# Moving the scaling of the second norm from VectorE to GpSimd in a fused RWKV and expert kernel

**Trace summary.** How to read it: one execution, slowest core, us unless ns; L and a number is a source line. 1 busy time by engine, 2 the same in 40 slices (tenths; PEclk the granted TensorE clock), 3 DMA queues, 4 the chain that set the end, 5 groups by cost and what they waited for, 6 DMA issues and landing times.

```text
span 367.8 us, 7537 instructions
## 1 busy us (share of the span) xinstructions
PE 308.0 (84%) x1767; PEld 239.1 (65%) x1768; DVE 263.7 (72%) x764; ACT 185.4 (50%) x361; POOL 156.6 (43%) x187
## 2 busy tenths in 40 slices
PE   2838767697775937898999999999999999999970
PEld 2414434363442625776888888888888888888860
DVE  3687987989899997776666665666566656577671
ACT  4357799788978563435333333333333333555540
POOL 2073001047746767765667533333333333333340
PEclk9996998858989667999999999999999999999996
DMA  7599204261167114111223314311111211344951
GB/s 237 182 245 395 103 0 66 49 120 53 51 123 149 53 36 107 56 54 57 64 83 88 96 45 113 87 44 57 43 43 43 58 44 43 99 124 140 281 165 44
DMA packets 29625, 36.22 MB, mean 98 GB/s; under 512 B 4845, under 2 KB 21905, under 8 KB 29344
## 3 DMA queue, kind: packets, MB, share of 16 engines
q1 hardware_dynamic: 22560, 18.87, 18.9%
q0 software_dynamic: 6624, 16.86, 16.7%
q10 hardware_dynamic: 416, 0.20, 0.2%
HBM read 24.27 MB, written 12.09 MB: 99 GB/s over the span
## 4 chain that ended last, share of the span: by engine, by line
PE 60%; DVE 18%; ACT 9%; issue 7%; DMA 2%; POOL 1%; SPq 0%; DVEq 0%; ACTq 0%; POOLq 0%
PE bank L715 17%; PE bank L698 8%; PE bank L699 8%; PE bank L700 8%; PE bank L707 8%; DVE bn L1009 2%; PE bank L649 2%; DVE pmax L1084 2%; PE bank L624 1%; DVE arena L1101 1%; ACT xn L808 1%; PE bank L608 1%; PE bank L544 1%; DMA wmod<-in_wmod 1%; ACT w L901 1%
## 5 line engine op out<-in xcount | busy, mean ns | idle before, releaser
L488 POOL DMA_INDIRECT choice_rows<-arena,X x71 | 70.0, 986 | 111.9 <-ACT arena L953 96.3
L715 PE MATMUL bank<-w,arena 128*128 x568 | 75.5, 276 | 1.8 <-DVE xTl L1346 1.0
L953 ACT ACTIVATE arena<-bank,X 128x128 f32<-128x128 f32 x71 | 26.1, 367 | 93.9 <-PE bank L715 93.9
L715 PEld LDWEIGHTS bank<-w,arena 128*128 128x128 f32 x568 | 69.0, 192 | 3.1 <-issue 3.0
L1344 DVE CAST xTh<-bank 128x128 fp32r<-128x128 f32 x71 | 20.7, 291 | 64.7 <-PE bank L649 63.6
L698 PE MATMUL bank<-w13h,xTh 128*128 x142 | 62.2, 438 | 1.5 <-DVE xTl L1346 1.5
L700 PE MATMUL bank<-w13h,xTl 128*128 x142 | 56.0, 394 | 0.0
L699 PE MATMUL bank<-w,xTh 128*128 x142 | 56.0, 394 | 0.0
L943 ACT ACTIVATE arena<-bank 128x512 f32<-128x512 f32 x71 | 42.3, 598 | 23.6 <-PE bank L700 23.6
L1353 DVE TENSOR_TENSOR arena<-arena,bank 128x512 f32<-128x512 f32 x71 | 48.2, 679 | 2.8 <-ACT arena L943 2.6
L707 PE MATMUL bank<-ident,arena 128*128 128x128 f32 x284 | 42.8, 273 | 1.9 <-DVE arena L1359 1.7
(11 more groups left out here) (184 smaller groups left out, 470.8 us busy)
## 6 DMA issues: line engine op xcount, KB each, us to landing
X<-expert_rows SPq DMA_DIRECT2D x71, 65.0 KB, 1.9
w13h<-in_w POOLq DMA_DIRECT2D x8, 512.0 KB, 8.2
w<-in_w POOLq DMA_DIRECT2D x8, 512.0 KB, 7.6
hrow<-choice_rows SPq DMA_DIRECT2D x7, 512.0 KB, 5.0
w<-in_w SPq DMA_DIRECT2D x1, 2048.0 KB, 12.4
out<-xs SPq DMA_DIRECT2D x7, 256.0 KB, 4.7
choice_rows<-arena,X POOLq DMA_INDIRECT x71, 2.4
expert_rows<-padrow SPq DMA_DIRECT2D x16, 65.0 KB, 7.5
```

Of the source, the lines that this page charges most:

```text
L488: pool.indirect_dma_start(y_d, bass.IndirectOffsetOnAxis(ap=X[b][:, C:C + 1].bitcast(U32), axis=0), yy[b][:], None, bounds_check=2 * TOKEN ...
L715: m = pe.matmul(pY, hhT[b % 2][:, k * P:(k + 1) * P], w2[:, bass.ds(off + k * P, P)], start=k == 0, stop=k == FB - 1)
```

**Old kernel.**

| what | value |
|---|---|
| time before, median of 3 (lowest to highest) | 369.43 us (367.88 to 370.03) |
| profiled execution: its time, its span | 369.56 us, 367.8 us |
| busy in the span | PE 84%, DVE 72%, ACT 50%, POOL 43% |
| 50 to 65 us (step 2): DVE, ACT, POOL busy | 12.01, 14.08, 1.79 us |
| 82 to 97 us (step 4): DVE, ACT, POOL busy | 12.83, 12.63, 11.65 us |
| 97 to 113 us (step 5): DVE, ACT, POOL busy | 15.58, 13.62, 8.20 us |
| 113 to 128 us (step 6): DVE, ACT, POOL busy | 14.48, 9.19, 11.67 us |
| 186 to 340 us (expert stage): PE busy | 153.98 of 154 us |
| rstd2 of step 4 (ACT L798): start, duration | 84.70 us, 0.20 us |
| norm2 of step 5 on DVE (L1039), four tiles | 101.82 to 103.07 us |
| one pair of DMAs of add_low on POOL (L479) | 1.88 us |

**Reference program.**

```python
# x: [16, 256, 128], c: [16, 128]; mod = silu(c) @ wmod gives sa, ca, ga, sb, cb, gb
h = layernorm(x) * (1 + ca) + sa
x = x + ga * attn(h)                       # WKV recurrence over 256 tokens
h = layernorm(x) * (1 + cb) + sb           # (x - m) / sqrt(v + eps): "norm2"
# ffn: logits = h @ gate_w.T; two experts of eight for each token
x = x + gb * sum_e wte[:, e] * ((silu(h @ w1[e].T) * (h @ w3[e].T)) @ w2[e].T)
```

**Patch.** The `norm2` of chunks 0 to 6 is now issued by Pool (that of chunk 7 stays on VectorE). Chunks 0 to 2 come ahead of the first round of scatters; chunks 3 and 4 behind the third and the thirteenth scatter of round 0; chunks 5 and 6 at the same places of round 1. The `add_low` of chunks 4 and 5 move from between the two rounds into round 0, each right behind a norm2. VectorE's routing steps that ran in the middle of norm2 now run in a group of four. Before VectorE writes new means into `mv2`, it waits until Pool has read the old ones.

```diff
--- before.py
+++ after.py
@@ -489,28 +489,54 @@
                     y_d, bass.IndirectOffsetOnAxis(ap=X[b][:, C:C + 1].bitcast(U32), axis=0), yy[b][:], None,
                     bounds_check=2 * TOKENS - 1, oob_is_err=False).then_inc(S(f"y_landed{b}"), 16)
 
-            for r in range(ROUNDS):
-                if r < SINGLE:
-                    for c in (2 * r + 2, 2 * r + 3):
-                        add_low(c)
+            def norm2(c):
+
+                pool.wait_ge(S("rstd2_ready"), c + 1)
+                for t in range(TILES):
+                    m = pool.tensor_scalar(xn2[:, t, :], xs[:, c * TILES + t, :], mv2[:, t, 0:1], rstd2[:, t:t + 1],
+                                           ALU.subtract, ALU.mult)
+                m.then_inc(S("xn2_ready"), 1)
+
+            def round_ready(r):
                 pool.wait_ge(S("slots_ready"), r + 1)
                 pool.wait_ge(S("weights_ready"), r + 1)
                 pool.wait_ge(S("rows_ready"), r * 2 + 2 if r < SINGLE else SINGLE + r + 1)
+
+            def scatter(r, t, g):
                 q = pair_of(r)
                 places = slot_last[:, q - SINGLE] if r >= SINGLE else slot
+                pool.indirect_dma_start(
+                    rows_d, bass.IndirectOffsetOnAxis(ap=places[:, g, t:t + 1].bitcast(U32), axis=0),
+                    hrow[:, q % 2, t // TILES, g, t % TILES, :], None)\
+                    .then_inc(S("rows_landed" if r < SURE_ROUNDS else "rows_late"), 16)
+
+            norm2(0)
+            norm2(1)
+            add_low(2)
+            norm2(2)
+            add_low(3)
+            for r in range(SINGLE):
+                round_ready(r)
+                for n in range(2 * PAIRT):
+                    scatter(r, n // 2, n % 2)
+                    if n == 2:
+                        norm2(2 * r + 3)
+                        if r < SINGLE - 1:
+                            add_low(2 * r + 4)
+                    elif n == 12:
+                        norm2(2 * r + 4)
+                        if r < SINGLE - 1:
+                            add_low(2 * r + 5)
+                pool.wait_ge(S("rows_landed"), PAIR_DMAS * (r + 1))
+                address(r + 2)
+            for r in range(SINGLE, ROUNDS):
+                round_ready(r)
                 w = window(r)
-                for t in range(w.start, w.stop):
-                    for g in range(2):
-                        if r >= ROUNDS - 2:
-                            j = (r - (ROUNDS - 2)) * RING + (t - w.start) * 2 + g
-                            send(j, j % RING)
-                        pool.indirect_dma_start(
-                            rows_d, bass.IndirectOffsetOnAxis(ap=places[:, g, t:t + 1].bitcast(U32), axis=0),
-                            hrow[:, q % 2, t // TILES, g, t % TILES, :], None)\
-                            .then_inc(S("rows_landed" if r < SURE_ROUNDS else "rows_late"), 16)
-                if r < SINGLE:
-                    pool.wait_ge(S("rows_landed"), PAIR_DMAS * (q + 1))
-                    address(q + 2)
+                for n in range(2 * TILES):
+                    if r >= ROUNDS - 2:
+                        j = (r - (ROUNDS - 2)) * RING + n
+                        send(j, j % RING)
+                    scatter(r, w.start + n // 2, n % 2)
 
             with pool.Fori(HEAD // RING, NT // RING, 1) as i:
                 for b in range(RING):
@@ -1004,12 +1030,14 @@
             dve.wait_ge(S("cond"), 2)
             dve.tensor_tensor(csilu[:], cT[:], cinv[:], ALU.mult).then_inc(S("csilu_ready"), 1)
 
-            def stats(c, rows, bn, mv, told, ready, go=None):
+            def stats(c, which, rows, bn, mv, told, ready, go=None):
                 for k in range(TILES):
                     m = dve.bn_stats(bn[:, k, :], rows(k))
                 m.then_inc(S(told), 1)
                 if go:
                     go()
+                if which == 2 and not (isinstance(c, int) and c == 0):
+                    dve.wait_ge(S("xn2_ready"), c)
                 dve.wait_ge(S(told), c + 1)
                 settle(dve)
                 for k in range(TILES):
@@ -1017,10 +1045,10 @@
                 m.then_inc(S(ready), 1)
 
             def stats1(c):
-                stats(c, lambda k: xs[:, bass.ds(c * TILES + k, 1), :], bn1, mv1, "stats1", "moments1_ready")
+                stats(c, 1, lambda k: xs[:, bass.ds(c * TILES + k, 1), :], bn1, mv1, "stats1", "moments1_ready")
 
             def stats2(c, go):
-                stats(c, lambda k: pAttn[:, k * P:(k + 1) * P], bn2, mv2, "stats2", "moments2_ready", go)
+                stats(c, 2, lambda k: pAttn[:, k * P:(k + 1) * P], bn2, mv2, "stats2", "moments2_ready", go)
 
             def shift(c, sh, mv, rstd, known, ready):
                 dve.wait_ge(S(known), c + 1)
@@ -1307,9 +1335,7 @@
                 if has2:
                     shift1_(c + 2)
                 go()
-                if not is0:
-                    norm2(c - 1, go)
-                go()
+                go(4)
                 means(c, par_of(c, odd), go)
                 go(STAGES)
                 if isinstance(c, int) and c == NCH - 2:
```

**Estimate beforehand.** VectorE and ScalarE share the front stage's bound, TensorE sets the time from 142 us. Early steps -2.3 us and Pool's lateness +5.3 give +3.0, perhaps 0.5 absorbed: 372.0 us, range 368.4 to 376.0.

**After the run.** The kernel now needs 4.3% more time.

The change makes the kernel slower: 389.06 us median of four runs (385.44 to 392.87) against 369.73 us, with a ratio of 1.0434 and a 95% interval of 1.0312 to 1.0556. So the change costs 19.3 us by the medians and 16 us by the ratio, and some 5 us of the profiled span (389.7 us) are not the change's. Where its time goes is plain, but its single microseconds are compared with other kernels with that reserve.

What follows compares the result with a forecast made beforehand.

Steps and rivals of the forecast that it cites:

- the gain in the early steps: First three steps of the front stage: relieving VectorE of norm2, about 1.1 us each, gives back about 2.3 us together.
- the faster outcome: Pool delivers norm2 promptly, slack absorbs the 3.5 us stall, five of seven saved VectorE scalings remain gain: 365.5 us; chance 0.18.

**Why the prediction was wrong.**

The prediction was 372.0 us, slower by 2.6 us, with 376.0 as the upper bound; the change costs 16 to 19 us. Direction and place were right: it had VectorE wait for the token numbers that Pool writes, and the expert stage start late because the second round of scatters lands late. The size was not: the price of a scaling on Pool and the gain in the early steps were wrong, and two costs were left out.

**Main cause.** Pool runs its queue in order (in the timelines no scatter passes a scaling or a wait that stands ahead of it), and the change put work of its own between the scatters whose landing starts the expert stage: four scalings of a chunk (norm2), 18.4 us together in the profiled execution, and two pairs of weight DMAs (add_low). With such scalings at the same places but their results unused, the weight DMAs moved as in the change, and VectorE's scaling as before, the kernel took 387.05 us against 368.08, as large a loss as that of the change. By parts: moving the two pairs of weight DMAs into the first round of scatters alone cost 5.3 us (375.25 against 369.94); the last two norm2 alone, in the second round, 8.5 us (376.55 against 368.08); all seven norm2 without the move 12.4 us (380.49 against 368.08), so the first five add some 4. In the profiled execution of the change, one of the longer, the first expert tile is taken at 163.61 us and not at 141.95, and the span grew by 21.9 us.

**The norm2 on Pool was put at 1.8 us; it took 4.7.** This is the term that was missed most: the four between the scatters took 18.4 us and not 7.2. The price came from one operation on two tensors, 128x2048 in 4.51 us, scaled down to 0.28 us for 128x128 and a guessed fixed part. That row says nothing of a tensor_scalar with two per-partition scalars: four of those tiles took 3.36 us in the first 10 us of a run, where VectorE has no scans, 0.84 each, where one operation on 128x512 took 1.05. VectorE does the same four in 1.1 us. The Trainium skill (GPSIMD Engine Reference, 4.1 Engine selection) sends elementwise work to VectorE and calls GpSimd about 2 times slower for two inputs and roughly line-rate for one; on the direction the trace agrees, but here the factor is 3 away from the scans and over 4 in the kernel, and the measurement decides.

**The two engines hold each other up, and the prediction had no term for it.** While VectorE runs its scans on two SBUF tensors, Pool's first tile takes up to 2.46 us; started after the scans, a norm2 took 4.0 us and not 4.7. The other way too: in the kernel before, one scan took 4.85 us where the others take 1.22, beside Pool's 128x2048 operation. That operation ran from 20.23 to 24.74 us, and the scan ended 1.09 us after it, at 25.83, which is nearly the length of a whole undisturbed scan. This timeline of the kernel before shows it:

```profile
20.98 4.85 DVE L1098 TENSOR_TENSOR_SCAN arena<-arena 128x512 f32<-128x512 f32 x1
25.75 1.19 DVE L1101 TENSOR_TENSOR_SCAN arena<-arena 128x512 f32<-128x512 f32 x1
```

The Trainium skill (GPSIMD Engine Reference, 1. Specifications) names the cause, SBUF interfaces shared with VectorE, in contention with its instructions on two SBUF inputs; these rows agree.

**The early steps were to give back 2.3 us and lost 5.1.** Taking about 1.1 us a step from VectorE was counted as gain. But the first scaling ended at 43.48 us (38.41 and 5.07), against about 41.2 on VectorE, and TensorE idled 37.0 us in all ahead of the transposes of the scaled rows (xn2), against 21.1 before. It was not Pool's load: with the same load on Pool and xn2 from VectorE the first scatter started at 79.75 us, as before (79.84); with xn2 from Pool it started at 84.92 in the change and at 84.34 with the weight DMAs put back. The late xn2 is the likely reason; the change's new order of VectorE's routing steps and its wait before new means are written came with it and were not tried apart. TensorE also needed longer for these steps. Windows of steps 1 to 3, before and then after (borders, length, busy us of PE, PEld, DVE, ACT and POOL with instructions, granted clock as a share of full speed, DMA share, GB/s):

```profile
37.00:52.00 15.00, 11.85 (x48) 6.15 (x46) 13.94 (x39) 12.45 (x28) 0.00 (x0) 1.00 0.16 58
52.00:66.00 14.00, 9.48 (x39) 5.93 (x39) 11.08 (x32) 12.91 (x25) 1.79 (x2) 0.88 0.40 67
66.00:83.00 17.00, 14.05 (x59) 8.85 (x58) 15.10 (x54) 13.72 (x26) 4.29 (x5) 0.70 0.41 75
```

```profile
37.00:53.00 16.00, 11.49 (x43) 6.84 (x43) 11.29 (x31) 12.01 (x25) 5.06 (x4) 0.79 0.15 50
53.00:71.00 18.00, 13.56 (x43) 8.36 (x42) 11.77 (x33) 13.63 (x25) 6.85 (x6) 0.72 0.34 58
71.00:88.00 17.00, 13.23 (x62) 7.83 (x61) 15.97 (x55) 14.07 (x27) 8.61 (x9) 0.80 0.38 67
```

The mean granted clock of the three steps was 1.00 (2.4 GHz throughout), 0.88 and 0.70 before and 0.79, 0.72 and 0.80 after (mixes of 2.4 and 1.2 GHz): lower in the first two and higher in the third. With the weight DMAs put back it was 0.89, 0.72 and 0.80. TensorE was busy for 35.4 us before and for 38.3 in either kernel after. How much of the 5.1 us is clock and how much waiting was not separated.

**The landing behind add_low was missed.** The last three scatters of the first round stand right behind 1 MB of weights: their landing took 4.24 us in the change, 3.94 with the move alone, and 1.36 with add_low put back, against an assumed 1.7 with the writing of the numbers.

**What held.** VectorE stopped at its step on the second round's rows until the token numbers came (idle 6.43 us). Pool's add_low did have to wait within the first round until ScalarE had negated the weights: 4.8 us were foreseen, 1.83 came in the change, as the longer norm2 took up part of it, and 7.03 with the move alone. The slack between the landing of the second round and the first expert tile shrank from 7.1 us to 3.6.

**The sum.** The first expert tile was forecast at 145 us and taken at 163.61 in the profiled execution, 18.6 us later. Four norm2 11.2 us longer, early steps 7.4 us worse, a landing 2.9 us longer and a wait 3.0 us shorter make an estimated 18.5; smaller differences cancel. Two slips in the prediction's reckoning change nothing: the second add_low of the first round would end at 107.9 us and not 107.6, and five scalings of 1.1 us kept as gain would give 363.9 us and not 365.5 for the faster outcome.

**What stays open.** With norm2 as two wide operations of 3.1 us together the kernel still took 388.46 us against 368.31. Compared with the kernel whose scalings on Pool are unused (387.05 us), its second round was 2.3 us shorter (31.7 and 33.9), but its first scatter came 3.1 us later (82.88 and 79.75) and its first round took 1.0 us more (40.1 and 39.1), with a wait for the negation of 5.14 us and not 1.58. Against the change itself this is not a full account: the trace of the change is of one of its longer runs, and VectorE was held in its scans by an amount that was not measured apart. Nor does the run with unused scalings show that late results cost nothing, since its total is made up differently. So work on Pool between the scatters is shown to be enough for the loss; that a shorter norm2 at these places would repair it is not.

**What to carry to other kernels.**

An engine that issues the DMAs on the way to the next stage is not free because it is half idle: read what its in-order queue must deliver and when, and count all that is put between as delay. Price an operation on another engine by a row of the same form (operands, scalars, size) on that engine, or measure it in a quiet stretch first. Then look whether two engines lengthen each other: here the longest and the shortest duration of one repeated instruction (4.85 and 1.22 us) already show it in the trace of before.

**What was not expected of the hardware.**

- A tensor_scalar of 128x128 fp32 with two per-partition scalars took Pool 0.79 us, and 0.84 on average of four in the first 10 us, against 0.28 us of its affine_select on the same size.
- Contention goes both ways: Pool's tile 2.46 us beside two scans, VectorE's scan 4.85 us beside Pool's 128x2048 operation, and even a 128x4 operation of VectorE 0.93 us beside Pool, where it took 0.13 to 0.16 in the kernel before.
